# A warping path found by summing over a mask, and filler products ahead of the waits in a two-layer decoder on one NeuronCore

## The diff under test

It has three parts. (1) The exit table goes. `diag` is now "diagonal not above up", one operation fewer. DVE sums m1 = 2 * left + diag in two halves; ACT makes from it U (1 where m1 is 0) and a mask of the cells left by the diagonal (1 where m1 is 1), three activations for each half. The path is then found column by column, from the last to the first: mark the row of entry, scan the column, and count its cells, diagonals twice, with an accumulator (`spent`); the count gives the entry row of the next column. POOL marks nothing. (2) `keep_warm` gets 6 products in place of 28 ahead of the path, seven products of 64 columns follow each column's turns, and 24, 18 and 18 products stand before `sources` and the first tile of the first routing, and before the first tile of the second. (3) The low part of the biases is taken behind `route`. SP waits for `ups_ready` instead of `row_found` before it loads experts 3 and 4, and the six banks of the turned path are copied out by ACT, ACT, ACT, DVE, ACT, DVE instead of ACT and DVE by turns.

```diff
-        WARM_PATH = 28
+        WARM_ROUTE = (24, 18, 18)
+        WARM_PATH, WARM_STEP = 6, 7
...
-        r_ptm = ring.take(*[act, dve] * 3)
+        r_ptm = ring.take(act, act, act, dve, act, dve)
...
-            sp.wait_ge(s["row_found"], SC - 1)
+            sp.wait_ge(s["ups_ready"], 2)
...
-            for c in range(SC - 1, SC // 2 - 1, -1):
-                if c < SC - 1:
-                    pool.wait_ge(s["row_found"], SC - 1 - c)
-                nc.gpsimd.tensor_scalar(OH[:, c * S:(c + 1) * S], iota[0:T, 1:S + 1], ecol[:, c:c + 1], None,
-                                        ALU.is_equal).then_inc(s["column_marked"], 1)
...
-            sc.wait_ge(s["steps_summed"], 1)
-            nc.scalar.activation(U[:, 0:NS], U[:, 0:NS], ACT.Copy, bias=1.0).then_inc(s["ups_ready"], 1)
+            for n, cols in enumerate((slice(NS // 2, NS), slice(0, NS // 2))):
+                sc.wait_ge(s["steps_summed"], n + 1)
+                nc.scalar.activation(U[:, cols], m1[:, cols], ACT.Relu, bias=ones[0:T, 0:1], scale=-1.0)
+                link(nc.scalar.activation(dl[:, 1, cols], m1[:, cols], ACT.Square, bias=ones[0:T, 0:1], scale=-1.0))
+                nc.scalar.activation(dl[:, 1, cols], dl[:, 1, cols], ACT.Relu, bias=ones[0:T, 0:1], scale=-1.0)\
+                    .then_inc(s["ups_ready"], 1)
...
-            for i, slot in enumerate(r_ptm):
-                h, c4 = i % CH, 1 - i // CH
-                pe.wait_ge(s["path_ready"], 2 - c4)
-                dst = bank(slot)
-                for j in range(4):
-                    c = 4 * c4 + j
-                    last = turn(dst[0:CR, j * T:(j + 1) * T], Pm[:, c * S + h * CR:c * S + (h + 1) * CR], T)
-                filled(last)
+            for c in range(SC - 1, -1, -1):
+                slots = r_ptm[(1 - c // 4) * CH:(2 - c // 4) * CH]
+                dst = [bank(x) if c % 4 == 3 else ps[:, x.bank, :] for x in slots]
+                for _ in range(WARM_STEP if c < SC - 1 else 0):
+                    mm(dst[0][:, 4 * T:512], ident[:, :], ident[:, 0:512 - 4 * T])
+                pe.wait_ge(s["path_ready"], SC - c)
+                for h in range(CH):
+                    last = turn(dst[h][0:CR, c % 4 * T:(c % 4 + 1) * T], Pm[:, c * S + h * CR:c * S + (h + 1) * CR], T)
+                    if c % 4 == 0:
+                        filled(last)
...
+            keep_warm(r_src0, WARM_ROUTE[0])
             sources(r_src0, 0)
+            keep_warm(r_xt0[0], WARM_ROUTE[1])
...
             sources(r_src, 4)
+            keep_warm(r_xt[0], WARM_ROUTE[2])
...
-            link(v.tensor_tensor(m1v, cu, cl, ALU.min))
-            link(v.tensor_tensor(diag, cd, m1v, ALU.is_le))
-            ve.sem_inc(s["choices_ready"], 1)
             link(v.tensor_tensor(m1v, cu, cd, ALU.min))
+            v.tensor_tensor(diag, cd, cu, ALU.is_le).then_inc(s["dve_link"], 1)
...
-            v.tensor_tensor(rows, diag, view(iota, 0, [[0, SC], [1, S]], (0, T)), ALU.mult).then_inc(s["exits_ready"], 1)
-            v.tensor_tensor(T1.rearrange("p (c i) -> p c i", c=SC), left,
-                            view(iota, 1, [[0, SC], [1, S]], (0, T)), ALU.mult).then_inc(s["exits_ready"], 1)
-            v.scalar_tensor_tensor(U[:, 0:NS], dl[:, 0, :], -1.0, dl[:, 1, :], ALU.mult, ALU.subtract)\
-                .then_inc(s["steps_summed"], 1)
-            ve.wait_ge(s["exits_ready"], 2)
-            for c in range(SC):
-                ins = v.tensor_tensor_scan(Ex[:, c * S:(c + 1) * S], Ex[:, c * S:(c + 1) * S], T1[:, c * S:(c + 1) * S],
-                                           0.0, ALU.max, ALU.max)
-            link(ins)
+            for cols in (slice(NS // 2, NS), slice(0, NS // 2)):
+                v.scalar_tensor_tensor(m1[:, cols], dl[:, 1, cols], 2.0, dl[:, 0, cols], ALU.mult, ALU.add)\
+                    .then_inc(s["steps_summed"], 1)
...
-            for c in range(SC - 1, 0, -1):
-                v.scalar_tensor_tensor(junk[:, :], iota[0:T, 1:S + 1], ecol[:, c:c + 1],
-                                       Ex[:, c * S:(c + 1) * S], ALU.is_equal, ALU.mult,
-                                       accum_out=ecol[:, c - 1:c]).then_inc(s["row_found"], 1)
-                ve.wait_ge(s["row_found"], SC - c)
...
-            for hi in (NS, NS // 2):
-                n = NS // 2
-                if hi == n:
-                    ve.wait_ge(s["column_marked_too"], SC // 2)
-                v.tensor_tensor_scan(view(Pm, hi - 1, [[-1, n]]), view(U, hi, [[-1, n]]),
-                                     view(OH, hi - 1, [[-1, n]]), 0.0, ALU.mult, ALU.add).then_inc(s["path_ready"], 1)
+            ve.wait_ge(s["steps_summed"], 2)
+            for n, c in enumerate(range(SC - 1, -1, -1)):
+                cols = slice(c * S, (c + 1) * S)
+                v.tensor_scalar(OH[:, cols], iota[0:T, 1:S + 1], spent[:, c + 1:c + 2] if n else 1.0, ecol[:, c + (n > 0):c + 1 + (n > 0)],
+                                ALU.add, ALU.is_equal).then_inc(s["column_marked"], 1)
+                if n:
+                    v.tensor_scalar(ecol[:, c:c + 1], ecol[:, c + 1:c + 2], spent[:, c + 1:c + 2], 1.0,
+                                    ALU.subtract, ALU.add).then_inc(s["row_found"], 1)
+                if n == 0:
+                    ve.wait_ge(s["ups_edged"], 1)
+                if c % (SC // 2) == SC // 2 - 1:
+                    ve.wait_ge(s["ups_ready"], 1 + n // (SC // 2))
+                ve.wait_ge(s["column_marked"], n + 1)
+                v.tensor_tensor_scan(view(Pm, cols.stop - 1, [[-1, S]]), view(U, cols.stop, [[-1, S]]),
+                                     view(OH, cols.stop - 1, [[-1, S]]), 0.0, ALU.mult, ALU.add)\
+                    .then_inc(s["path_ready"], 1)
+                ve.wait_ge(s["path_ready"], n + 1)
+                if c:
+                    v.scalar_tensor_tensor(junk[:, :], dl[:, 1, cols], 1.0, Pm[:, cols], ALU.add, ALU.mult,
+                                           accum_out=spent[:, c:c + 1]).then_inc(s["steps_counted"], 1)
...
+            route(0, E0, NT0, WN0, rt0, r_rank0, r_src0, token_id0)
             ve.wait_ge(s["bias0_hi_ready"], 1)
             v.tensor_tensor(bias0_s[32:64], bias0[32:64], bias0_s[32:64], ALU.subtract).then_inc(s["bias0_ready"], 1)
-            route(0, E0, NT0, WN0, rt0, r_rank0, r_src0, token_id0)
```

More of the change, by code:

```diff
@@ L146, in decoder_kernel @@
         ecol = sb("ecol", [T, SC])
+        spent = sb("spent", [T, SC])
         ctxT = ctxT_r[:, 0:KD * B * S].rearrange("p (k n) -> p k n", k=KD)
@@ L477, in decoder_kernel @@
                  "p0_exp", "s0_ready", "bb_ready", "csq_ready", "dsk_clear", "costs_clear", "ln_arg", "row_found",
[L478 to L479 removed]
+                 "column_marked", "inv_ready", "dist_ready",
+                 "wkv_loaded", "dtw_op", "costs_moved", "ctx_reloaded", "choices_ready", "ups_ready",
                  "compose_done", "esel_ready", "path_ready", "logits_exp", "logits_ready",
@@ L759, in _ @@
                            channel_multiplier=B, allow_small_or_imprecise_dtypes=True).then_inc(s["order_ready"], 1)
-            pool.wait_ge(s["path_ready"], 2)
+            pool.wait_ge(s["path_ready"], SC)
             nc.gpsimd.memset(bias0, 0.0).then_inc(s["bias0_clear"], 1)
@@ L1784, in _ @@
                             view(einb, 0, [[1, SEG], [0, B]]), ALU.mult).then_inc(s["esel_ready"], 1)
-            empty(r_e[0], v.tensor_copy(ecol[:, SC - 1:SC], bank(r_e[0])[0:T, 0:1]))
+            empty(r_e[0], v.tensor_scalar(ecol[:, SC - 1:SC], bank(r_e[0])[0:T, 0:1], 1.0, None, ALU.add))
             ve.wait_ge(free[dve], r_e[0].count)
-            for c in range(SC - 1, 0, -1):
-                v.scalar_tensor_tensor(junk[:, :], iota[0:T, 1:S + 1], ecol[:, c:c + 1],
-                                       Ex[:, c * S:(c + 1) * S], ALU.is_equal, ALU.mult,
-                                       accum_out=ecol[:, c - 1:c]).then_inc(s["row_found"], 1)
-                ve.wait_ge(s["row_found"], SC - c)
@@ L1794, in _ @@
-            for c in range(SC // 2):
-                v.tensor_scalar(OH[:, c * S:(c + 1) * S], iota[0:T, 1:S + 1], ecol[:, c:c + 1], None,
-                                ALU.is_equal).then_inc(s["column_marked_too"], 1)
-            ve.wait_ge(s["ups_ready"], 1)
-            ve.wait_ge(s["ups_edged"], 1)
-            ve.wait_ge(s["column_marked"], SC // 2)
-            for hi in (NS, NS // 2):
-                n = NS // 2
-                if hi == n:
-                    ve.wait_ge(s["column_marked_too"], SC // 2)
-                v.tensor_tensor_scan(view(Pm, hi - 1, [[-1, n]]), view(U, hi, [[-1, n]]),
-                                     view(OH, hi - 1, [[-1, n]]), 0.0, ALU.mult, ALU.add).then_inc(s["path_ready"], 1)
+            ve.wait_ge(s["steps_summed"], 2)
@@ new lines, in _ @@
+            for n, c in enumerate(range(SC - 1, -1, -1)):
[17 more added lines that the diff above has]
+                                           accum_out=spent[:, c:c + 1]).then_inc(s["steps_counted"], 1)
```

(3 more changed lines are left out.)

13 lines of the change are left out of this document (5 added, 8 removed).

## What the kernel has to compute

```python
D = _pairwise_euclidean(small, large)          # small: ctx, 375 rows; large: x, 112 rows
R = _dtw_cost(D)                               # R[i,j] = D[i,j] + min(R[i-1,j], R[i,j-1], R[i-1,j-1])
i_idx, j_idx, valid = _backtrack(R, T_small, T_large)
...
# _backtrack, one step: diagonal, up or left, the first of the smallest
cd = R[i-1, j-1]; cu = R[i-1, j]; cl = R[i, j-1]
choice = jnp.argmin(jnp.stack([cd, cu, cl]))
ni = jnp.where(choice <= 1, i - 1, i)
nj = jnp.where((choice == 0) | (choice == 2), j - 1, j)
...
contrib = small[i_idx] * valid[:, None].astype(small.dtype)
expanded = jnp.zeros((T_large, d), dtype=small.dtype).at[j_idx].add(contrib)
```

## Where the time went without the edit

| | us |
|---|---|
| median of 3 runs | 697.76 |
| lowest, highest | 672.49, 698.99 |
| the profiled execution | 671.22 |
| its span, first to last instruction | 669.4 |
| mean granted clock of TensorE | 0.837 |
| PE busy | 474.3 |
| DVE busy | 405.2 |
| ACT busy | 222.2 |
| POOL busy | 180.1 |

### Profiler output for the unedited kernel

The page is one execution under the profiler, slowest core; times in us unless marked ns, Lnnn a source line. Parts: engine busy times, 40 slices in busy tenths (PEclk is TensorE's granted clock), DMA queues, the critical chain, the costliest instruction groups (busy, mean ns, idle before and its releaser), DMA issues.

```text
span 669.4 us, 8444 instructions
## 1 busy us (share of the span) xinstructions
PE 474.3 (71%) x2516; PEld 366.5 (55%) x2516; DVE 405.2 (61%) x1319; ACT 222.2 (33%) x630; POOL 180.1 (27%) x269
## 2 busy tenths in 40 slices
PE   7979994500000059639999998889999797689990
PEld 6964563400000057535777788778788466468860
DVE  6059766999899994561622225677774255824445
ACT  2365930300000102402222201179994544135410
POOL 5004150030000041214374222621100511065344
PEclk9898998655555576758999999999999898779995
DMA  5301021277100069502112113031003501045624
GB/s 165 115 11 31 8 32 30 38 135 96 22 0 3 6 232 295 134 8 64 48 60 75 41 40 111 0 112 48 1 2 115 168 2 55 1 116 162 141 88 117
DMA packets 48776, 49.02 MB, mean 73 GB/s; under 512 B 14672, under 2 KB 41876, under 8 KB 48508
## 3 DMA queue, kind: packets, MB, share of 16 engines
q1 hardware_dynamic: 40972, 33.34, 17.7%
q0 software_dynamic: 7760, 15.14, 9.9%
HBM read 36.11 MB, written 9.31 MB: 68 GB/s over the span
## 4 chain that ended last, share of the span: by engine, by line
PE 50%; DVE 30%; issue 5%; ACT 4%; DMA 4%; SPq 4%; POOL 2%; another core or an unknown queue 1%; DVEq 0%; POOLq 0%; ACTq 0%
PE ps L1121 42%; PE ps L1124 8%; DVE big L1718 7%; DVE mtmp L1713 3%; SPq L564 2%; DVE big L2031 1%; DVE rk L2023 1%; ACT N_r L907 1%; DVE big L1759 1%; DVE big L1760 1%; SPq L560 1%; ACT big L879 1%; DVE big L1774 1%; DMA big<-in_L_attn_wo 1%; DVE big L1804 1%
## 5 line engine op out<-in xcount | busy, mean ns | idle before, releaser
L1121 PE MATMUL ps<-big,ctxT_r 128*128 x368 | 112.5, 439 | 0.0
L879 ACT ACTIVATE big<-ps 112x448 f32<-112x448 f32 (+4 forms) x82 | 50.0, 629 | 91.5 <-PE ps L1121 45.6
L1121 PEld LDWEIGHTS ps<-big,ctxT_r 128*128 128x128 f32 x368 | 66.1, 195 | 15.7 <-issue 10.6
L1121 PE MATMUL ps<-ones,esel 8*112 8x1 f32 x2 | 0.5, 331 | 104.1 <-DVE esel L1783 104.1
L1124 PE MATMUL ps<-ident,big 112*112 112x112 f32 (+5 forms) x401 | 61.7, 283 | 14.9 <-DVE big L2031 4.3
L1718 DVE TENSOR_TENSOR_SCAN big<-mtmp,big 32x47 f32<-32x47 f32 x248 | 62.5, 287 | 11.6 <-DMA big<-Vc_r 11.6
L1124 PEld LDWEIGHTS ps<-ident,big 112*112 112x112 f32 (+5 forms) x401 | 47.0, 151 | 30.9 <-DVE big L2031 8.4
L879 ACT ACTIVATE ctxT_r<-ps 128x256 f32<-128x256 f32 (+3 forms) x74 | 31.1, 432 | 84.4 <-PE ps L1124 73.0
L1121 PEld LDWEIGHTS ps<-ones,esel 8*112 8x112 f32 x2 | 0.4, 280 | 104.5 <-DVE esel L1783 104.5
L1121 PE MATMUL ps<-big 112*128 112x112 f32 (+4 forms) x434 | 55.4, 306 | 0.5 <-PE ps L1121 0.3
L1121 PEld LDWEIGHTS ps<-big 112*128 112x128 f32 (+3 forms) x434 | 47.0, 184 | 3.6 <-issue 1.0
(11 more groups left out here) (264 smaller groups left out, 994.8 us busy)
## 6 DMA issues: line engine op xcount, KB each, us to landing
big<-in_L_ffn_W SPq DMA_DIRECT2D x16, 512.0 KB, 7.2
routed<-Vc_r SPq DMA_DIRECT2D x29, 128.0 KB
big<-in_ctx SPq DMA_DIRECT2D x4, 750.0 KB
ctxT_r<-in_ctx POOLq DMA_DIRECT2D x4, 750.0 KB, 20.4
big<-in_L_ffn_Wg SPq DMA_DIRECT2D x16, 128.0 KB, 2.5
big<-in_L_ffn_Wu SPq DMA_DIRECT2D x16, 128.0 KB, 2.5
big<-in_L_ffn_Wd SPq DMA_DIRECT2D x16, 128.0 KB, 2.5
normed<-N_r SPq DMA_DIRECT2D x2, 896.0 KB, 5.2
```

Of the source, the lines that this page charges most:

```text
L879: return nc.scalar.activation(dst, src, func, **kw).then_inc(free[act], 1)
L1121: return nc.tensor.matmul(dst, lhsT, rhs, start=first, stop=last)
```

## Measured

The edit saved 2.8% of the run time.

The changed kernel took 658.08 us (median of four runs: 652.25, 653.68, 662.47, 693.16), the kernel before, beside it on the same chip, 685.12 (671.62, 672.49, 697.76, 698.99). The ratio is 0.972 (95% interval 0.966 to 0.977): faster by 2.8%. The forecast was 653.3, with 648 to 682 as its range.

The account below looks back on a forecast made before the run. DVE alone was taken to bound the kernel from 184 to 252 us, so savings there should reach the end. The terms summed to -17.9 us from the profiled 671.22, hence 653.3 us, range 648 to 682.

Parts of the forecast that it names:

- Exit table: DVE's stretch of 16.36 us for the exit table goes; making m1 in two halves takes 3.3: -13.1 us.
- rival 2: Segment rows come late: the 13 segment steps wait for transfers, margin only 0.6 us; 656 to 658 us, 1 in 10.
- Path: Finding the path on DVE alone, eight chained rounds of 2.2 us, 17.0 us against 13.6: +3.5, bounds +2.1 and +6.
- Turning: Behind the path's end only three turns and two DVE copies, 2.45 us instead of 4.1: -1.6, bounds -1.0 and -2.2.
- Clock at the expansion: Products between rounds keep PE's clock higher for the expansion's 36 records: -1.7 us, bounds 0 and -3.1.
- Biases: 0.95 us of DVE work on the biases' low part moved behind `route`, `ranks` hardly earlier: -0.1 us.
- Routing (a): 24 products before `sources` in the first routing, so that it runs at about half its 3.57 us: -0.3 us.
- (b): 18 products before the first gathered rows, for a quicker first expert row: -0.8 us, at best -1.8, at worst +0.3.
- (c): 18 products in the second routing, 0.6 us too long, against faster cold rows: -0.5 us, bounds -1.0 and +0.5.
- Rival 3: The expert loop starts cold and stays so, some 3.6 us a tile; ten cold tiles give 689 us; 1 in 25.
- rival 1: PE falls behind in the path at low clock, rounds of 3.2 us instead of 2.2: 663 us; 1 in 10.
- The upper height: The changed kernel's median might be a run 26.5 us higher, 679.8 us, cause not known; 1 in 4.

Follow-up runs that it names:

- E2: The changed kernel without the seven 64-column products between the path's columns: 651.91 us, ratio 0.974.
- E10: The changed kernel plus five more products ahead of the second and the third group of turns in the last layer's attention: six runs, 652.15 to 668.27 us.
- E7: The changed kernel without the seven between-round products, plus ten more ahead of the second and third groups of turns in the last layer's attention: 654.78 us.
- E8: The changed kernel without the seven between-round products and without the 20 ahead of the first group of turns in the last layer's attention: 659.61 us.
- E5: The kernel before with only the 24, 18 and 18 products in the two routings added: median 675.67 us, ratio 1.004.
- E6: The changed kernel without the seven products between rounds and without the routings' 24, 18 and 18: 653.40 us, ratio 0.971.
- E11: The changed kernel with 128 columns instead of 64 in the seven products between the path's rounds, in a bank of their own: 652.17 us.
- E3: The changed kernel with three instead of seven 64-column products between the path's columns: 656.01 us, ratio 0.975.
- E1: The changed kernel repeated unaltered, 13 runs: median 666.94 us, ratio 0.977 to the kernel before.
- E9: The kernel before plus five more products ahead of the second and the third group of turns in the last layer's attention: 671.62 to 676.02 us, ratio 1.002.
- E12: The changed kernel with 128-column products between the path's rounds and ten more products in the last layer's attention: 653.59 us, ratio 0.974.

## Looking back

### Why the prediction was right, and where it was not

*Choices, -3.3:* measured 210.09 against 213.48, with a start 0.16 later: 3.5.

*Exit table, -13.1:* 210.09 to 213.36 is 3.27 us instead of 16.36. Right to 0.1. The margin of 0.6 us for the segments' transfers held (rival 2 did not happen), and ACT's six activations ran beside the steps; they took 1.54 us at a mean pitch of 1.49 instead of 1.35, from 211.85 to 220.85, and nobody waited.

*Path, +3.5:* 222.76 to 238.88, 16.1 us, against 13.6: +2.5. A round is 2.08, not 2.2: the tiny `ecol` operation hides in the tail of the mark (0.47 at 224.88, `ecol` at 225.27, scan at 225.39), and the product with its accumulator takes 0.60 instead of 0.66.

*Turning, -1.6:* where PE keeps up (E2), from the last scan's end, 238.88, to 241.48: 2.6 against 4.1, so -1.5. These four terms bring the expansion from 256.91 to 241.48 in E2: 15.4 us, where 14.5 were forecast.

*Clock at the expansion, -1.7:* anything between its bounds, by the execution: 8.00 us for the 36 records with the clock up (E10), against 10.91: -2.9; with it low at the start 9.64 (E7) to 10.15 (E8), -1.3 to -0.8, or 11.04 in the profiled one, +0.1. No trace has the middle that I took. Nor is the gain kept: E10's expansion ends 1.4 us before E2's, and `sources` starts at 277.81 in the one and 277.80 in the other, since E10's 24 products ahead of it take 7.34 us and E2's 6.15.

*Biases, -0.1:* with the low part ahead of `route` PE still waits before `ranks` (E5: they start at 288.44, wo's turns end at 288.08); with it behind, no longer. From wo's landing to the end of `sources` E6 takes 11.4 us and the kernel before 11.9, with no products in either: -0.5, too small to be tested by a time.

*Routing (a), -0.3, bounds -1.3 and +0.7:* from wo's landing to the end of `sources`: 11.4 without the products (E6), 10.3 (E2) and 11.0 (the changed kernel's profile) with them; and in E5 13.0 against the 11.9 of before. So -1.1, -0.4 and +1.1; E11's 12.6 is +1.2. It depends on when the clock rises in the 24 products: 6.15, 6.82, 8.17 and 8.36 us in these four. The bound of +0.7 was missed by 0.4 in E5 and 0.5 in E11. *(b), -0.8:* too small. `sources` to the end of the first row is 10.2 before, 8.5 after: -1.7, nearly my best case; the clock held through the wait for the gathered rows. *(c), -0.5:* as forecast the 18 products end a little late; E2's third product row of the second expert layer starts 13.6 us behind `sources`, before it was 14.1. Behind them `TENSOR_LOAD`, which I cost at nothing, is no longer hidden for certain. In the changed kernel's profile it runs from 607.9 to 610.0, the products end at 610.0 too, and the first tile's turn starts after 0.96 us in which no transfer is waited for:

```profile
611.00 0.63 PE L1123 MATMUL ps<-ident,ctxT_r 128*128 128x128 f32 x4 [0.96 <-issue]
```

That is 10.0 us behind the start of `sources`, where before it was 7.8; the faster product rows make up for it. No run separates the load from the 18 products.

Rival 3, a cold expert loop, did not show: the earlier trace rows's second row of 1.96 is there in every trace.

**Where it failed: rival 1 and its chance.** I gave PE falling behind in the path 1 in 10, and it happens in 11 of 17 runs of the changed kernel, by their times (the two traced ones show it). Two steps failed. First, the price of a product: the 0.36 us of "up to 7 x 0.36" came from records counted in windows, where a record that crosses an edge is counted twice; the row of 28 products in 8.13 us has both clocks in it and hid that. At the low clock it is 0.42, so the round is 2.91 + 0.71 = 3.62 us, not 3.2, and the expansion starts 10.6 us behind the forecast's 242.4. The case also counted eight such rounds, and there are seven. Second, "a run that keeps PE busy has raised the clock within 4 us": true of the row that I read, and not a law; here PE was busy for 28 us at 1.2 GHz. The time of this case, 663, was close (8 runs at 662 to 670, middle 664.8), partly by luck, since the price was too low and the number of rounds too high. The mechanism is the one that I had named; its price and its share were wrong.

The Trainium skill (TensorE: Matmul & The Clock Gate, "Part 4: PE-mode transpose") says that turns don't count as busy in the same way for the clock; by it I should have given rival 1 more. E2 and E3, where turns are most or much of PE's work in the path and the clock stays down, agree with it. Against it stand the changed kernel's profile, where turns are only 0.71 of 3.62 us and the clock stays down too, and the kernel before, where PE does nothing but turns from 435.28 to 443.03 and the granted clock is 1.00 in every window of 2 us between 434 and 444. No run here takes the turns away.

**The upper height.** The forecast added 26.5 us with a chance of 1 in 4 and no cause; it was 5 of 17 (16 of 66 before). The place is shown: 448 to 508 us at 1.2 GHz, 276 records where 467 fit. That the wait of 1.13 us starts it is likely, not proven. Nine traces have it bare; in four of them (the changed kernel, E1, E5, E6) the clock falls right behind it, and in none of the four where it is filled. With it filled, 30 runs of four kernels (E7, E9, E10, E12) have no high one, and the two with a counterpart that often is high (E9, E10) would do so by chance once in some 200 at the shares of all runs. That number is to be taken with care: beside E9 only 2 of 17 were high, and none of the 13 runs of E2, E6 and E8 is, with the wait bare or longer. What stays open is why the clock falls there in only some of the runs, and why it then stays down for 60 us when E6 recovers in 7 and E8 in 14.

So the median of 658 is the middle between a run of the kernel that I forecast (652 to 654, E2 and E11 show it) and one of rival 1; that it came out so near to 653.3 is the luck of four draws, and the median of all 17 is 664.95. Where PE keeps up the gain is 19 to 20 us (the lower 50 runs of before have their middle at 672); two thirds of the changed kernel's executions give 12 of it back in the path.

### What to carry to other kernels

Products that fill waits have to fit the wait at the low clock, not at the high one: count them so that PE keeps up at 1.2 GHz (three here, or none), or the gain depends on which clock an execution gets. Read what such a product costs from a row that has one clock only, and look at all runs' times before pricing a change: the large heights in them were stages with two clocks here, and the granted clock by windows finds those. Smaller ones need a trace of their own, as E6's transfer shows. A median of four drawn from four heights says little; the repeat with 13 moved it by 9 us.

### What the runs showed of the hardware that was not expected

- An f32 product of 64 columns (two records) costs what one of 128 does. The records of both start 0.213 us apart at 1.2 GHz (the changed kernel's trace) and 0.112 at 2.4 GHz: seven products from 226.62 to 228.14 in E10, seven of 128 columns from 228.51 to 230.09 in E11, 0.22 and 0.23 each.
- TensorE can be busy for 28 and for 60 us with small products and turns and keep 1.2 GHz (windows above), and run the same instructions at 2.4 GHz in the trace of a kernel that differs elsewhere (E10 for the path, the kernel before for the attention).
- The same instructions of the attention recovered their clock within 7 us in E6 and 14 us in E8, and after the same wait of 1.13 us as E6's they stayed at 1.2 GHz past 508 us in the changed kernel.
